# A multi-head attention and edge-MLP kernel: the maximum is subtracted by TensorE, heads are summed by additions, and a loop step begins with its scatter

**Profiler page.** One profiled execution on the slowest core, in us unless ns is written; L12 is line 12 of the kernel. 1 busy time (PEld: TensorE's weight loads), 2 busy tenths in 40 slices (PEclk: granted clock), 3 DMA queues, 4 the chain that ended last, 5 costly groups with the idle time before them and its releaser, 6 DMA issues.

```text
span 847.0 us, 13204 instructions
## 1 busy us (share of the span) xinstructions
PE 759.0 (90%) x3637; PEld 566.8 (67%) x3638; DVE 631.3 (75%) x1117; ACT 426.7 (50%) x832; POOL 308.2 (36%) x298
## 2 busy tenths in 40 slices
PE   6889996677899974999999999999999999769996
PEld 5666774343347534888888888888888644737774
DVE  7897789998655424999998999989898326443667
ACT  3444012232252213878878888888887325532340
POOL 2412004334050027775556666656630004321120
PEclk9899999998999995999999999999999989669999
DMA  9522205001300677765555555555541000000001
GB/s 249 180 90 91 99 1 199 1 0 52 110 0 1 215 245 150 158 144 119 117 118 117 115 133 112 124 117 124 112 87 64 12 1 19 0 1 0 0 0 50
DMA packets 41674, 74.71 MB, mean 88 GB/s; under 512 B 12724, under 2 KB 17228, under 8 KB 41263
## 3 DMA queue, kind: packets, MB, share of 16 engines
q0 software_dynamic: 18352, 46.24, 24.0%
q1 hardware_dynamic: 23294, 28.13, 10.3%
HBM read 66.75 MB, written 7.60 MB: 88 GB/s over the span
## 4 chain that ended last, share of the span: by engine, by line
PE 72%; DVE 15%; issue 5%; ACT 4%; POOL 1%; DMA 1%; DVEq 0%; ACTq 0%; SPq 0%; POOLq 0%
PE banks L704 10%; PE banks L959 7%; PE banks L946 7%; PE banks L947 7%; PE banks L948 7%; PE banks L733 4%; PE banks L710 4%; PE banks L975 4%; PE banks L712 3%; PE banks L711 3%; PE banks L924 3%; DVE smx L1234 2%; PE banks L941 2%; PE banks L929 2%; DVE WA L1239 2%
## 5 line engine op out<-in xcount | busy, mean ns | idle before, releaser
L404 POOL DMA_INDIRECT WA<-dst_table,idx_now x68 | 115.5, 1698 | 24.6 <-issue 19.8
L947 PE MATMUL banks<-w_lo,h_hi 128*128 128x512 f32 x272 | 107.5, 395 | 0.0
L946 PE MATMUL banks<-w_hi,h_hi 128*128 128x512 f32 x272 | 107.5, 395 | 0.0
L948 PE MATMUL banks<-w_hi,h_lo 128*128 128x512 f32 x272 | 107.2, 394 | 0.0
L395 POOL DMA_INDIRECT WA<-src_table,idx_now x68 | 72.4, 1065 | 36.9 <-POOL idx_now L391 26.4
L959 PE MATMUL banks<-oh,mB 128*128 x600 | 74.5, 269 | 0.9 <-issue 0.9
L959 PEld LDWEIGHTS banks<-oh,mB 128*128 128x128 f32 x600 | 73.1, 192 | 2.2 <-issue 2.0
L1360 DVE SCALAR_TENSOR_TENSOR mB<-uB,banks 128x512 f32<-128x512 f32 x68 | 46.7, 687 | 26.0 <-ACT uB L611 25.5
L609 ACT ACTIVATE uB<-uB 128x512 f32<-128x512 f32 x68 | 43.1, 634 | 43.4 <-DVE uB L1382 43.4
L948 PEld LDWEIGHTS banks<-w_hi,h_lo 128*128 128x128 f32 x272 | 51.1, 188 | 12.3
L733 PE MATMUL banks<-oh_cnt,oh_src 128*128 128x512 f32 x136 | 51.5, 462 | 8.6 <-DVE oh_cnt L1129 8.6
(11 more groups left out here) (257 smaller groups left out, 1879.0 us busy)
## 6 DMA issues: line engine op xcount, KB each, us to landing
WA<-in_L_gnn_W SPq DMA_DIRECT2D x6, 1024.0 KB, 6.7
eaT<-eaT_dram SPq DMA_DIRECT2D x34, 128.0 KB, 2.1
WA<-in_L_gnn_W POOLq DMA_DIRECT2D x4, 1024.0 KB, 9.8
eaT_dram<-eaT_out SPq DMA_DIRECT2D x3, 1280.0 KB, 4.5
WA<-in_L_gnn_Ws SPq DMA_DIRECT2D x3, 1024.0 KB, 15.7
WA<-in_edge_attr SPq DMA_DIRECT2D x2, 768.0 KB, 10.2
WA<-src_table,idx_now POOLq DMA_INDIRECT x68, 3.5
WA<-dst_table,idx_now POOLq DMA_INDIRECT x68, 4.5
```

The costliest lines, as they stand in the source:

```text
L404: eng.indirect_dma_start(out=G[:, 2 * k + j, :], out_offset=None, in_=dst_table, in_offset=bass.IndirectOffsetOnAxis(ap=idx_now[:, k, 2 + ...
L946: eng.matmul(to, hi, w2_hi[:, c, :], start=False, stop=False)
L947: eng.matmul(to, hi, w2_lo[:, c, :], start=False, stop=False)
L948: mm = eng.matmul(to, lo, w2_hi[:, c, :], start=False, stop=(c == NT - 1))
```

**Old kernel.**

| what | value |
|---|---|
| time, median of 3 runs | 845.2 us (843.17 to 846.17) |
| the profiled execution's own time | 848.88 us |
| its span in the trace | 847.0 us |
| busy share of the span: TensorE, VectorE, ScalarE, GpSimd | 90%, 75%, 50%, 36% |
| 112 to 202 us (attention): busy TensorE, VectorE, ScalarE, GpSimd | 60.7, 83.3, 25.5, 26.5 us of 90.0 |
| 290 to 690 us (edge MLP): the same | 381.4, 312.3, 279.6, 206.2 us of 400.0 |
| granted TensorE clock in these two stretches | 0.94 and 0.97 |

**Computes.**

```python
# L0: attention over N = 512 nodes, H = 8 heads of 64
scores = jnp.einsum('nhd,mhd->nhm', q, k) / np.sqrt(HEAD)
scores = jnp.where(adj[:, None, :] == 0, -1000000000.0, scores)
attn = jax.nn.softmax(scores, axis=1)
attn_out = jnp.einsum('nhm,mhd->nhd', attn, v).reshape(N, D_OUT)
...
# L1: edge MLP over E = 8704 edges, sorted by dst
edge_feat = jnp.concatenate([x[src], x[dst], edge_attr], axis=-1)
h = mish(edge_feat @ W1 + b1)
messages = mish(h @ W2 + b2)
agg = jax.ops.segment_sum(messages, dst, num_segments=x.shape[0])
```

**Modification.** In the attention, the scores are left open in the accumulators and four fp32r matmuls per step (`less_maximum`) add the maximum times a negated identity to them; ScalarE exponentiates from the accumulators into `S3` in two halves, and the next scores wait for it. The sum over the heads is three contiguous additions of 1024, 512 and 256 elements per partition in place of one reduction of 2048. GpSimd's half of the final multiplication moves to VectorE. TensorE's order in the attention is rewritten, with `uniform` cut in halves around `attend`, and ScalarE's copy `take_half(0)` comes one step earlier. In the edge MLP, `scatter` moves from between the two layers to the front of a TensorE step. Two hunks that only drop the names `att_rest` and `SHARE` are left out.

```diff
@@ -124,10 +124,11 @@
             kT = sb("kT", [P, NT, N], to=a)
             v = sb("v", [P, NT, D], to=a)
             S = sb("S", [P, 2, HEADS, HALF], to=a)
-            smx = sb("smx", [P, HALF], to=a)
+            smx = sb("smx", [P, HALF], f32r, to=a)
             ssm = sb("ssm", [P, 2, HALF], to=a)
 
         S3 = [WA[:, k, :].rearrange("p (h n) -> p h n", n=HALF) for k in (0, 1)] + [S[:, 0]]
+        sums = y[:, 0:2, :].rearrange("p t (h n) -> p (t h) n", n=HALF)
         unmask = hT
         w1c_raw = mask[:, 0, :]
         b2_raw = mask[0:33, 1, :]
@@ -173,6 +174,7 @@
 
         banks = ctx.enter_context(nc.psum_tensor("banks", [P, 8, 512], f32))
         bank = [banks[:, i, :] for i in range(8)]
+        raw = banks[:, 0:4, :].rearrange("p b (i n) -> p (b i) n", n=HALF)
 
 
         s = {name: ctx.enter_context(nc.semaphore(name)) for name in """
@@ -367,11 +368,7 @@
                 eng.dma_start(slot(4 + c), rows(ins["L0_gnn_W1"][:, c * D:(c + 1) * D])).then_inc(s["f1_in"], 16)
 
 
-            for u in range(2 * NT):
-                rest = S3[u % 3][:, SHARE:HEADS, :]
-                eng.wait_ge(s["s_masked"], u + 1)
-                eng.tensor_tensor(rest, rest, ssm[:, u % 2, :].unsqueeze(1).to_broadcast([P, HEADS - SHARE, HALF]),
-                                  ALU.mult).then_inc(s["att_rest"], 1)
+            eng.wait_ge(s["att_ready"], 2 * NT)
             for half in range(2):
                 eng.dma_start(w1c_raw[half * DE:(half + 1) * DE, :], ins["L1_gnn_W1"][2 * D:2 * D + DE, :]).then_inc(s["w1c_in"], 16)
                 eng.dma_start(b2_raw[32 * half:32 * half + 1, :], ins["L1_gnn_b2"].rearrange("(a d) -> a d", a=1)).then_inc(s["b2_in"], 16)
@@ -537,6 +534,7 @@
 
             take_group(2, sums_c)
             eng.activation(ea_sums[:, :], bank[4][:, :], ACT.Copy).then_inc(s["ct_taken"], 1)
+            eng.activation(ident_r[:, :], ident[:, :], ACT.Copy, scale=-1.0).then_inc(s["ident_done"], 1)
 
             eng.wait_ge(s["deg_ready"], NT)
             eng.activation(dlog[:, :], deg[:, :], ACT.Ln, bias=1.0).then_inc(s["dlog_done"], 1)
@@ -553,11 +551,14 @@
 
             for u in range(2 * NT):
                 k = u % 2
-                eng.wait_ge(s["s_sub"], 2 * u + 2)
-                eng.activation(S3[u % 3], S3[u % 3], ACT.Exp).then_inc(s["s_exp"], 1)
-                if u == NT + 1:
+                need(eng, s["av_done"], u - 2)
+                for part in range(2):
+                    at = slice(part * HEADS // 2, (part + 1) * HEADS // 2)
+                    eng.wait_ge(s["s_sub"], 2 * u + part + 1)
+                    eng.activation(S3[u % 3][:, at, :], raw[:, at, :], ACT.Exp).then_inc(s["s_exp"], 1)
+                if u == NT:
                     take_half(0)
-                eng.wait_ge(s["s_sum"], u + 1)
+                eng.wait_ge(s["s_sum"], 3 * u + 3)
                 eng.activation(ssm[:, k, :], ssm[:, k, :], ACT.Ln).then_inc(s["s_log"], 1)
                 eng.wait_ge(s["s_log"], u + 1)
                 eng.activation(ssm[:, k, :], ssm[:, k, :], ACT.Exp, scale=-1.0).then_inc(s["s_rec"], 1)
@@ -804,27 +805,37 @@
                 half, m = u // NT, u % NT
                 for hd in range(HEADS):
                     if hd % 4 == 0:
-                        need(eng, s["s_sub"], 2 * u - 1 + hd // 4 if u else 0)
+                        need(eng, s["s_exp"], 2 * u - 1 + hd // 4 if u else 0)
                     at, lo = place(hd), HD * (hd % 2)
                     mm = eng.matmul(bank[at // 2][:, at % 2 * HALF:(at % 2 + 1) * HALF],
                                     kT[lo:lo + HD, hd // 2, m * P:(m + 1) * P],
-                                    qT[lo:lo + HD, hd // 2, half * HALF:(half + 1) * HALF], start=True, stop=True)
+                                    qT[lo:lo + HD, hd // 2, half * HALF:(half + 1) * HALF], start=(hd % 4 < 2), stop=False,
+                                    skip_group_check=True)
                 mm.then_inc(s["s_ready"], 1)
 
-            def uniform(u):
+            def less_maximum(u):
+
+                eng.wait_ge(s["s_max"], u + 1)
+                for b in range(4):
+                    mm = eng.matmul(bank[b].rearrange("p (i n) -> p i n", n=HALF), ident_r[:, :],
+                                    smx[:, :].unsqueeze(1).to_broadcast([P, 2, HALF]), start=False, stop=True,
+                                    skip_group_check=True)
+                    if b % 2:
+                        mm.then_inc(s["s_sub"], 1)
+
+            def uniform(u, chunks=range(NT)):
 
                 half, m = u // NT, u % NT
                 eng.wait_ge(s["unmask_ready"], m + 1)
                 if m == 0:
                     need(eng, s["av_taken"], NT * half)
-                for c in range(NT):
+                for c in chunks:
                     eng.matmul(bank[4 + c][:, half * HALF:(half + 1) * HALF], v[:, m, c * P:(c + 1) * P],
                                unmask[:, m, half * HALF:(half + 1) * HALF], start=(m == 0), stop=False, skip_group_check=True)
 
             def attend(u):
                 half, m = u // NT, u % NT
                 eng.wait_ge(s["att_ready"], u + 1)
-                eng.wait_ge(s["att_rest"], u + 1)
                 for hd in range(HEADS):
                     lo = HD * (hd % 2)
                     mm = eng.matmul(bank[4 + hd // 2][lo:lo + HD, half * HALF:(half + 1) * HALF],
@@ -841,23 +852,34 @@
             eng.wait_ge(s["qkv_taken"], 2 * NT)
             scores(0)
             project_in(2 * NT)
+            eng.wait_ge(s["ident_done"], 3)
+            less_maximum(0)
             project_in(2 * NT + 1)
             scores(1)
             project_in(2 * NT + 2)
+            less_maximum(1)
             project_in(2 * NT + 3)
             eng.wait_ge(s["qkv_taken"], 3 * NT)
             eng.wait_ge(s["ct_taken"], 7)
-            for u in range(2, 2 * NT + 2):
-                if u < 2 * NT:
-                    scores(u)
-                for w in {2: [0], 3: [1], 4: [2], 5: [3], 6: [4], 7: [5, 6], 8: [7]}.get(u, []):
-                    uniform(w)
-                if u == 2 * NT + 1:
-                    eng.wait_ge(s["wo_in"], 16)
-                    eng.wait_ge(s["av_taken"], NT)
-                    eng.wait_ge(s["s_sub"], 4 * NT)
-                    project(0)
-                attend(u - 2)
+            front, back = range(NT // 2), range(NT // 2, NT)
+            behind = {1: [(0, front), (0, back)], 2: [(2, front)], 3: [(3, front)], 5: [(4, front), (4, back)],
+                      6: [(5, back)], 7: [(6, back), (7, front), (7, back)]}
+            after = {1: [(1, front), (1, back)], 2: [(2, back)], 3: [(3, back)], 5: [(5, front)], 6: [(6, front)]}
+            for u in range(1, 2 * NT):
+                if u > 1:
+                    less_maximum(u)
+                for w, chunks in behind.get(u, []):
+                    uniform(w, chunks)
+                if u < 2 * NT - 1:
+                    scores(u + 1)
+                attend(u - 1)
+                for w, chunks in after.get(u, []):
+                    uniform(w, chunks)
+            eng.wait_ge(s["wo_in"], 16)
+            eng.wait_ge(s["av_taken"], NT)
+            eng.wait_ge(s["s_exp"], 4 * NT)
+            project(0)
+            attend(2 * NT - 1)
             project(1)
             eng.wait_ge(s["av_taken"], 2 * NT)
             project(2)
@@ -979,10 +1001,10 @@
 
             def step(n, q, quad, g, g_use, first=True, scatters=True, second=True):
 
+                if scatters:
+                    scatter(n - 6, (q - 6) % 4)
                 if first:
                     first_layer(n, q, quad, g, g_use)
-                if scatters:
-                    scatter(n - 6, (q - 6) % 4)
                 if second:
                     second_layer(n - 3, (q - 3) % 4, scattering=scatters)
@@ -1221,41 +1243,42 @@
                 eng.tensor_tensor(ssm[:, k, :], ssm[:, k, :], mask[:, m, half * HALF:(half + 1) * HALF], ALU.mult
                                   ).then_inc(s["s_masked"], 1)
                 eng.wait_ge(s["s_masked"], u + 1)
-                eng.tensor_tensor(S3[u % 3][:, 0:SHARE, :], S3[u % 3][:, 0:SHARE, :],
-                                  ssm[:, k, :].unsqueeze(1).to_broadcast([P, SHARE, HALF]), ALU.mult).then_inc(s["att_ready"], 1)
-
-            raw = banks[:, 0:4, :].rearrange("p b (i n) -> p (b i) n", n=HALF)
+                eng.tensor_tensor(S3[u % 3], S3[u % 3], ssm[:, k, :].unsqueeze(1).to_broadcast([P, HEADS, HALF]), ALU.mult
+                                  ).then_inc(s["att_ready"], 1)
+
             eng.wait_ge(s["mask_ready"], NT)
 
-            def differences(u):
+            def maximum(u):
 
                 eng.wait_ge(s["s_ready"], u + 1)
                 need(eng, s["s_sub"], 2 * u)
                 eng.tensor_reduce(smx[:, :], raw.rearrange("p h n -> p n h"), AX.X, ALU.max).then_inc(s["s_max"], 1)
-                eng.wait_ge(s["s_max"], u + 1)
-                need(eng, s["av_done"], u - 2)
```

(45 more changed lines are left out.)

**Predicted.** The prediction took VectorE to bound the settled attention step and TensorE the edge loop. From 845.2 us it took 15 for the attention and 4.5 for the edge loop, giving 826 us, range 819 to 834.

**After the run.** Change in run time: -2.6%.

The changed kernel took 824.44 us (median of 4 runs, 822.52 to 825.42) beside 845.68 us for the kernel before (median of 4, 843.17 to 848.48). The ratio is 0.9735 with a 95% interval of 0.9712 to 0.9759. The profiled execution spans 822.4 us against 847.0 before, so the two traces differ by 24.6 us where the medians differ by 21.2.

What follows compares the result with a forecast made beforehand.

Steps and rivals of the forecast that it cites:

- Attention, forecast 15 us: In the attention: five settled steps, the first two steps and the end behind the last maximum save together about 15 us.
- A settled step: In the attention: the step falls from 10.29 to 7.75 us with gaps, so five steps save 2.5 each, some 12.5.
- ScalarE's earlier copy of the first half: In the attention: copying the first half earlier costs about 1 us.
- The multiplication of all heads: In an attention step: the weights on VectorE double from 1.22 to about 2.45 us.
- gaps: In a settled attention step: VectorE's operations add up to 7.5 us, and with gaps to 7.75.
- VectorE's load fills and sets the new step: In the attention: VectorE's 2.29 + 0.41 + 2.45 + 2.3 = 7.5 us set the step, with TensorE's 7 to 7.5 just inside.
- the chain to look at runs through the scores: In an attention step: the chain maximum, subtraction, exponential, scores takes about 6.5 us.
- The first two steps: In the attention: the first two steps save nothing, since the projections of v pace them.
- The tail: Behind the last maximum: about 4 us go, as the reduction shrinks and GpSimd's 3.4 us multiplication is replaced.
- Edge loop, forecast 4.5 us: In the edge loop: the scatter in front saves 0.08 x 68 = 5.4 us, counted as 4.5.
- the switch from fp32 to fp32r: In the edge loop: one of two switches disappears with the scatter before the transposes, 0.08 us a step.
- The way to a slower kernel: In the edge loop: scatter's bounds and semaphores idle TensorE 0.4 us in 68 steps, 27 us, giving 857 us; slower 0.03.

**Why the prediction was right, and where its steps were off.**

**Attention, forecast 15 us, measured 17.6.** A settled step is one of the last five distances between maxima, behind the projections of v. The forecast took it from 10.29 to 7.75 us by adding up VectorE's work; it became 7.46 us, and five steps gave 13.8 us where 11.5 were counted (12.5 less 1 for ScalarE's earlier copy of the first half). With 4 us behind the last maximum the terms add up to 15.5, which the forecast rounded to 15. Three terms were off. The multiplication of all heads takes 2.29 us and not 2.45. The earlier copy cost 0.3 us (one step of 7.73), not 1. And 0.25 us were put in for gaps, where the rows of a step add up to 7.34 us and leave 0.13.

**The step of the reasoning that failed** is that VectorE's load fills and sets the new step, and that the chain to look at runs through the scores (6.5 us by the forecast; in the trace the next scores are complete 6.3 us after a maximum starts, over 1 us before the step ends). What sets the step is the ring maximum, subtraction, exponential, sum, and then the next maximum, which VectorE takes behind the sum. In both kernels VectorE idles ahead of the sum until the exponential is there, in most steps 0.39 us before and 0.19 us after. With 1.07 us of multiplication moved from VectorE to GpSimd, the sum still began 5.14 us after the maximum, and VectorE idled 1.26 us before it in place of 0.19. The forecast came out near because the ring (7.47 us) and VectorE's load (7.17) are nearly equal in this kernel.

**The main cause of the 21 us** is therefore this ring: it went from 2.30 + 2.37 + 1.92 + 3.7 = 10.3 us to 7.46 us, over five settled steps 13.8 us. It is the largest part and not the whole: 4.3 us went behind the last maximum and about 2 in the edge loop. TensorE's part of the subtraction that the ring waits for is 0.74 us in place of 2.37, and the additions take 2.35 us in place of 3.72. With the subtraction alone put back on VectorE the step was 9.57 us and the kernel took 839.1 us, and there VectorE's load of 9.43 us held it; with the single reduction alone put back the step was 8.76 us and the kernel took 838.3 us.

**The multiplication of all heads on VectorE** was counted as a cost of 1.2 us a step that the rest outweighs. It costs nothing, as it fits with the masking (0.42 + 2.29 us) into the 2.9 us in which VectorE would wait for the exponential. What TensorE's new order and the earlier copy are worth alone was not measured. With half of the heads back on GpSimd the kernel took 833.1 us, because GpSimd's multiplication held the first addition (2.03 us in place of 1.23). With the single reduction for the sum as well, sharing the multiplication made no difference (839.7 against 838.3 us, intervals that overlap). Each part's worth depends on the others, and these differences must not be added.

**The first two steps** were forecast to save nothing, and took 0.5 us more (23.2 us against 22.7; with the subtraction alone put back on VectorE they took 21.1). **The tail** behind the last maximum was forecast at 4 us, by a shorter sum and GpSimd's multiplication gone, and gave 4.3. The number is near, the path was another one in part. The chain of the kernel before ends like this (start us, us, what):

```profile
194.88 3.41 POOL WA L373
198.29 0.14 issue
198.42 3.68 PE banks L830 x16
202.10 3.63 PE banks L704 x8
205.73 1.88 PE banks L830 x16
```

GpSimd's multiplication of the step before the last holds TensorE, and the last `attend` (205.73) then waits for the first projection (L704) and not for GpSimd, which is done at 204.91 us. The `attend` at 198.42 us took 3.61 us from start to start at a granted clock of 0.50, behind 5.60 us in which TensorE was idle. In the changed kernel the same matmuls took 1.87 us at 1.00. At that pace GpSimd's end would have held the last `attend`, 0.6 us earlier than in this trace, so by these rows an estimated 0.6 of the 4.3 us are the clock's and 3.7 the shorter path's.

**Edge loop, forecast 4.5 us, measured about 2.** The forecast took 0.08 us a step for the switch from fp32 to fp32r that the new order saves. The mechanism was right and the size half. The first fp32r matmul behind fp32 ones delays the next by 0.08 to 0.09 us, and with the scatter in front one of two such places is gone: 0.31 us became 0.23. It is not the exit of the scatter's loop, since behind the scores of the first attention step, where there is no loop, the first fp32r matmul takes 0.33 us as well, and behind the fp32 transposes of the loop step, with no loop between, the first takes 0.20 us and the next of the same size 0.11:

```profile
111.82 2.00 PE L810 MATMUL banks<-qT,kT 64*128 64x256 f32 x16 [1.74 <-DVE kT L1197]
113.75 0.50 PE L711 MATMUL banks<-WA_r,hT_hi 128*128 128x512 f32 x1
114.08 0.39 PE L712 MATMUL banks<-WA_r,hT_hi 128*128 128x512 f32 x1
114.31 0.39 PE L713 MATMUL banks<-WA_r,hT_lo 128*128 128x512 f32 x1
```

But the scatter now takes 0.83 us in place of 0.81 and the transposes 0.37 in place of 0.35. A step gains 0.04 us and not 0.08, and 67 steps gained 2.0 us. Why the scatter and the transposes grew is open. With the scatter alone put back the 67 steps took 2.6 us more, of which 1.1 stand in the first two, at a clock of 0.51 for 3.7 us. Of the edge MLP's 3.8 us in the two profiled executions some 1.8 are not in these steps: about 1.7 are the clock's, since TensorE stood at the lower level for 6.8 us behind the loop before and for 3.4 us after. The medians differ by more, 829.1 us with the scatter alone put back against 824.4, with intervals too wide to tell 4.6 us from 2.6.

**The way to a slower kernel**, TensorE idle for 0.4 us a step at the scatter's bounds, did not come about. The scatter starts 0.23 us after the last matmul of the second layer, the pace of the matmuls before it.

The forecast of 826 us was 1.6 us from the measured 824.4. That it came so near is in part luck, as two errors cancelled: the attention gave 2.6 us more and the edge loop 2.5 us less. The two stretches together gave 19.6 us in the traces, beside 21.2 between the medians.

**What to carry to other kernels.**

When an engine looks full in a step, follow the step's chain from one maximum (or whatever repeats) to the next and see which of the engine's operations are in it. Here work that fitted in the wait of the ring cost nothing to add, and work taken out of the ring paid in full, until the load of the next engine was near (7.17 us of VectorE in a step of 7.47). Before work is shared with GpSimd, ask which VectorE operations will run beside it: here an addition with two inputs in on-chip memory took 2.03 us in place of 1.23, and a reduction, with one, did not change (3.69 and 3.71 us).

**What the runs showed of the hardware that was not expected.**

- VectorE and GpSimd shut each other out in operations that read two on-chip operands. An addition of 1024 elements per partition took 2.03 us beside a GpSimd multiplication and 1.23 us without one, and ended 1.08 us after GpSimd in two different kernels. GpSimd, starting 0.04 us after VectorE, took 3.39 us for 1024 elements and 2.85 us for 512, which is VectorE's 1.23 and 1.76 us and then 2.2 and 1.1 of its own. The Trainium skill, "SBUF — State Buffer", section "SBUF: two separate sides", calls this an exclusive lock that the operation which starts first keeps for its whole length; these rows agree.
- The first fp32r matmul behind fp32 ones delays the next by 0.08 to 0.10 us: 0.31 us between starts in place of 0.23 behind the scatter's loop, 0.33 in place of 0.23 behind the attention's scores, 0.20 in place of 0.11 behind the transposes (256 columns).
- The kernel before had this overlap of GpSimd too, but with a reduction, which GpSimd did not lengthen (3.72 us there, 3.71 us in the kernel with one reduction and no GpSimd work).
